# The order of the second norm's transposes and the attention weighting on TensorE, in two Swin blocks around a dynamic convolution pair

## The chip, the cores and the metric

The kernel runs on all 8 cores of one Trainium2 chip, each with its own 2 of the 16 images; the cores exchange nothing. The metric is the device time of the slowest core in microseconds (us). Each core has TensorE (PE, with its weight loads shown as PEld), VectorE (DVE), ScalarE (ACT), GpSimd (POOL) and the DMA queues of SyncE (SP). Each engine runs its own instructions in the order written, and waits on semaphores for the others. A difference of about 0.5% is what a measurement of this kernel can tell from none.

## The reference

Input x is 16 images of 56 x 56 pixels with 96 channels, all in float32. Four layers follow one another:

```
x = swin(x, window 8, shift 4)        # layer 0: 49 windows of 64 tokens an image
x = dynamic_conv(x); x = dynamic_conv(x)   # layers 1, 2
x = swin(x, window 7, shift 3)        # layer 3: 64 windows of 49 tokens an image

swin(x): xn = norm(x) * gamma + beta; roll, cut into windows
         q, k, v = xn @ qkv_w + qkv_b                # 6 heads of 16
         p = softmax(q k^T / 4 + bias + mask)        # per window and head
         x1 = x + unroll(p v) @ proj_w + proj_b
         return x1 + gelu(norm2(x1) @ w1 + b1) @ w2 + b2   # 384 hidden
dynamic_conv(x): masks by softmax over all pixels -> pooled features -> a 3x3 kernel
         per image (32 -> 32 channels) from a linear layer; project to 32, quick-gelu,
         convolve, quick-gelu, project to 96, add x
```

## The kernel before

Both Swin blocks are written by one function, `swin_block` (L298), called with the names "first" (layer 0) and "last" (layer 3). A tile is one window of both images of the core: 128 tokens in the first block, 98 in the last. Four tiles make a quad. The first block has 13 quads (12 of 4 tiles and one of 1), the last has 16.

The quads go through a software pipeline that is written out by hand. `swin_steps` calls a `step(k)` for each engine, with k from -3 to past the last quad, and each engine's `step` lists what it does in that step, for several quads at once. In step k of TensorE (L581), for quad k: transposes of the three slots of probabilities (`attend(k, s)`, L503), the weighting of the values with the transposed probabilities (`weigh(k, s)`, L516), the transposes of the attention's output (`att_transposed`, L527) and the projection (`project`, L537). For quad k+1: its key, value and query products and its scores (`score`, L491). For quad k-1: the transposes of the second norm's output (`xn2_transposed`, L546, whose matmuls are recorded at L425) and the three hidden matmuls (`hidden`, L550). For quad k-2: the second layer of the MLP (`mlp_out`, L570). For quad k+2: the transposes of the first norm's output.

In shape: `attend` is 12 transposes (4 for each of 3 slots), recorded at L512. `weigh` is 48 records at L522, 24 matmuls of 2 passes each, that use 128 rows and 64 columns (49 in the last block) of the array. `xn2_transposed` is 4 transposes over all 128 (98) rows and 96 columns. `score` is 48 records at L499 with 32 rows and 64 columns.

The other engines in step k that matter here:
- VectorE (L976): row maxima and bias additions of quad k; the sums and statistics of norm 1 for quad k+2 and of norm 2 for quad k-1 (`norm_stats`), after it has added the projection of quad k-1; placing finished windows into the image (first block); `v_copy`; `finish(k-2)`; `normalise2(k-1)` (L884), which makes what `xn2_transposed(k-1)` reads; then `attention_out(k)` (L937), which waits for all of `weigh(k)` and divides by the sums of the softmax; then `add_bias(k+1, 0)` (L924), which waits for `score(k+1)`.
- ScalarE (L726) copies transposes out of the accumulator banks and computes exp and gelu. Its order around the change: `prob_t_copy(k, 0..2)`, `query_copy(k+1)`, `xn2_t_copy(k-1)`, `gelu(k-1, 0)`, `att_t_copy(k)`.
- GpSimd subtracts maxima, computes inverse roots for both norms (L772), and normalises norm 1 (L803).

The bank of the second norm's transposes (`xn2_bank`, banks[1]) is also the bank of the first slot's probability transposes (`pt_bank[0]`), so those must have been copied out before it is written.

In step k = 9 of the first block the last block's bias tables are made as well: TensorE orders them with one matmul at the end of step 8 (L201), and VectorE adds the masks in four operations.

Of the kernel before, what the change touches and what calls it, by code (L numbers as in the profile page):

```python
# [22 lines left out]
SLOTS = HEADS // 2  # L23
# [274 lines left out]
def swin_block(nc, block, banks, name, weights, buffers, consts, x_in, image, y_out, later, before):  # L298
# [12 lines left out]
    FINAL = QUADS - 1  # L311
# [7 lines left out]
    def sem(label):  # L319
        return nc.alloc_semaphore(f"{name}_{label}")  # L320
# [64 lines left out]
    pt_done, pt_copied, av_done = sem("pt_done"), sem("pt_copied"), sem("av_done")  # L385
# [36 lines left out]
    def _(pe):  # L422
        def transpose_quad(out, tiles, rows, n):
            for t in range(n):
                last = pe.transpose(out[0:C, t * rows:(t + 1) * rows], tiles[:, t, :], ident[0:rows, 0:rows])  # L425
            return last
# [7 lines left out]
        def take_x(j):  # L434

            pe.wait_ge(x_cut, j + 1)
            if j == 0:
                pe.wait_ge(weights.folded, 3)
            if 0 < j < 4:
                pe.wait_ge(x_copied, j)  # L440
            for t in range(shape.tiles(j)):
                last = pe.transpose(x_ps[0:TOKENS, t, :], x_t[j % 2][:, t, :, :].rearrange("c i n -> c (i n)"),
                                    ident[0:C, 0:C])
            last.then_inc(x_taken, 1)

        def take_y(j):

            pe.wait_ge(y_done, j + 1)
            if j < FINAL:
                pe.wait_ge(gelu_done, 3 * (j + 1) + 2)  # L450
            else:
                pe.wait_ge(y_placed, j)
            transpose_quad(y_bank, y[j % 2], TOKENS, shape.tiles(j)).then_inc(y_taken, 1)

        def xn1_transposed(j):
            pe.wait_ge(xn1_done, j + 1)
            if j > 3:
                pe.wait_ge(y_done, j - 3)
            elif j == 1:
                pe.wait_ge(xn1_t_copied, 1)  # L460
            transpose_quad(xn1_bank, xn1, TOKENS, shape.tiles(j)).then_inc(xn1_t_done, 1)

        def key(j):
            n = shape.tiles(j)
            pe.wait_ge(xn1_t_copied, j + 1)
            if j > 0:
                pe.wait_ge(s_added, SLOTS * (j - 1) + 2)
            elif not from_image:
                pe.wait_ge(weights.folded, 1)
            pe.matmul(by_token(k_bank, n)[0:C], wqkv[:, C:2 * C], xn1_t[:, 0:n, :, 0:N],  # L470
                      start=True, stop=True).then_inc(k_done, 1)

        def query(j):
            n = shape.tiles(j)
            if j > 0:
                pe.wait_ge(s_added, SLOTS * j)
            pe.matmul(by_token(q_bank, n)[0:C], wqkv[:, 0:C], xn1_t[:, 0:n, :, 0:N],  # L477
                      start=True, stop=True).then_inc(q_done, 1)

        def value(j):  # L480
            if j > 2:
                pe.wait_ge(gelu_done, 3 * (j - 2))
            elif j > 0:
                pe.wait_ge(v_copied, j)
            for t in range(shape.tiles(j)):
                for img in range(2):
                    last = pe.matmul(v_ps[SLOT * img:SLOT * (img + 1), t, :, :, :].rearrange(  # L487
                        "p e s d -> p (e s d)"), xn1_t[:, t, img, :], wqkv[:, 2 * C:], start=True, stop=True)
            last.then_inc(v_done, 1)
# [13 lines left out]
        def attend(j, s):  # L503
            pe.wait_ge(exp_done, SLOTS * j + s + 1)
            if s == 0 and j > 0:
                pe.wait_ge(x1_done, j)
            elif s == 1 and j < FINAL:
                pe.wait_ge(k_copied, j + 2)
            elif s == 2 and j > 2 and to_image:
                pe.wait_ge(y_placed, j - 2)  # L510
            for t in range(shape.tiles(j)):
                last = pe.transpose(pt_bank[s][:, t * P:t * P + ROWS],  # L512
                                    prob[s][0:ROWS, t, :, :].rearrange("p e n -> p (e n)"), ident[0:ROWS, 0:ROWS])
            last.then_inc(pt_done, 1)
# [30 lines left out]

        def xn2_transposed(j):  # L546
            pe.wait_ge(xn2_done, j + 1)
            transpose_quad(xn2_bank, xn2, TOKENS, shape.tiles(j)).then_inc(xn2_t_done, 1)

        def hidden(j, i):  # L550
# [19 lines left out]
        def mlp_out(j):  # L570
            if j + 3 > FINAL:
                pe.wait_ge(y_done, j)
            for i in range(CHUNKS_OF_HIDDEN):
                pe.wait_ge(gelu_done, 3 * j + i + 1)
                for t in range(shape.tiles(j)):
                    for rows, tokens in halves(hid_t[:, i], t):
                        last = pe.matmul(mlp_ps[rows, t, :], tokens, w2[:, i, :], start=(i == t == 0),  # L577
                                         stop=(i == CHUNKS_OF_HIDDEN - 1), skip_group_check=True)
            last.then_inc(mlp_done, 1)

        def step(k):  # L581
            placed, earlier, prev, here, after, further, ahead = (
                0 <= k + n < QUADS for n in (-3, -2, -1, 0, 1, 2, 3))
            if k < 0 and not from_image:
                keep_warm(2, banks[1])
            if k == -1:
                before.wait_for_units(pe, GROUP + 1)
                before.wait_for_sums(pe, 4)
            if placed and to_image and k <= QUADS:
                take_y(k - 3)  # L590
            if after:
                key(k + 1)
                value(k + 1)
            if k == QUADS + 1 and to_image:
                take_y(k - 3)
                later.front_on_pe(pe, banks[4], 0)
            if earlier:
                mlp_out(k - 2)
            if k == QUADS + 1 and to_image:
                later.relu_on_pe(pe, banks[6], 1)  # L600
            if k == QUADS + 2 and to_image:
                take_y(k - 3)
                later.front_on_pe(pe, banks[1], 1)
                later.blocks_on_pe(pe, banks[0])
            if here:
                attend(k, 0)
            if k == -1:
                before.wait_for_units(pe, GROUP + 2)
            if after:
                query(k + 1)  # L610
            if ahead and from_image:
                take_x(k + 3)
            if k == -3:
                before.up_third(pe)
                before.sums(pe, 0)
            if k == -2:
                before.up_fourth(pe, (2, 3))
                before.sums(pe, 1)
            if k == -1 and from_image:
                xn1_transposed(k + 2)  # L620
            if here:
                attend(k, 1)
                attend(k, 2)
                for s in range(SLOTS):
                    weigh(k, s)
            if prev:
                xn2_transposed(k - 1)
            if k == QUADS and to_image:
                pe.wait_ge(y_placed, UPPER_PLACED)
                later.relu_on_pe(pe, banks[6], 0)  # L630
            if k == -1:
                before.wait_for_units(pe, GROUP + 4)
                if not from_image:
                    weights.order_rel(pe, banks[4])
                    weights.fold_beta2(pe, banks[6])
            if after:
                score(k + 1)
            if k == -1 and from_image:

                pe.matmul(o_bank[:, :], ones[:, 0:P], ones[:, :], start=True, stop=True)  # L640
            if prev:
                hidden(k - 1, 0)
            if here:
                att_transposed(k)
            if prev:
                hidden(k - 1, 1)
            if further and (k != -1 or not from_image):
                xn1_transposed(k + 2)
            if k == -2:
                before.up_fourth(pe, (0, 1))  # L650
            if prev:
                hidden(k - 1, 2)
            if here:
                project(k)
            if k == MASKS_AT:
                later.order_rel(pe, banks[6])

        def keep_warm(n, free):


            for _ in range(n):
                pe.matmul(free[:, 0:WARM], ones[:, 0:P], ones[:, 0:WARM], start=True, stop=True)

        if not from_image:
            pe.wait_ge(consts.cleared, 2)
            keep_warm(2, banks[1])
            weights.fold_beta1(pe, banks[0])
        swin_steps(shape, step)

    @block.scalar  # L670
# [1211 lines left out]
```

## Time and profile before

| | us |
|---|---|
| median of 3 runs | 485.27 (484.13 to 486.1) |
| the profiled execution | 485.33 |
| its span on the slowest core (0) | 483.3 |
| spans of the 8 cores | 478.6 to 483.3 |
| busy: TensorE / weight loads | 451.7 (93%) / 316.0 (65%) |
| busy: VectorE / ScalarE / GpSimd | 353.3 (73%) / 313.1 (65%) / 287.0 (59%) |
| mean granted TensorE clock, core 0 | 0.986 |
| TensorE's share of the chain that ended last | 78% |
| VectorE's share of that chain | 11% |

The span runs from the first to the last instruction of a core; the time of an execution also holds about 2 us around it. The chain that ended last is followed back from the last instruction, at each step to what released it. A matmul's end in the records is modelled, so neighbouring groups of matmuls overlap by some hundredths of a microsecond. The granted clock is the share of TensorE's full 2.4 GHz that it was given; 0.5 is 1.2 GHz. On core 0 it is at full speed but for short stretches near 21, near 195 and from 472 us on. The first block ends at about 206 us, the convolutions lie between, and the last block's steps with attention start at about 283 us.

### The profile page before, as it was taken

To read this page: it belongs to the slowest core of one execution; us is meant where nothing else is said; L and a number is where in the kernel's file an instruction comes from. 1 tells how busy PE (TensorE), PEld (TensorE's weight loads), DVE (VectorE), ACT (ScalarE), POOL (GpSimd) and SP (SyncE) were. 2 spreads that over 40 slices of the span, in tenths; PEclk is the share of its full clock that TensorE was granted. 3 is DMA by queue.
4 is the path that set the end of the run, shared out by engine and by line. 5 is a ranking of instruction groups with operands and counts; after the bars stand their busy time and mean duration, and the time that the engine had idled before them with its cause. 6 is when DMAs were issued, how large, how long until landed. Compare 5 with 4: busy or idle time off the path is not lost.

```text
span 483.3 us, 15674 instructions; the slowest of 8 cores (478.6 to 483.3 us)
## 1 busy us (share of the span) xinstructions
PE 451.7 (93%) x6451; PEld 316.0 (65%) x6451; DVE 353.3 (73%) x1252; ACT 313.1 (65%) x538; POOL 287.0 (59%) x413
## 2 busy tenths in 40 slices
PE   6789999999997999898988988999999999999986
PEld 4366677767675676544343466777777777777764
DVE  7878777897749877224543899888888888888851
ACT  1367777778775777463352366777777777778851
POOL 5558688755545642145094469777777777766320
PEclk9899999999999999899999999999999999999997
DMA  6414800000000000034061000000000000000000
GB/s 137 131 13 89 176 6 3 1 3 1 1 3 3 1 3 2 1 91 120 5 171 37 1 3 1 15 14 16 14 14 16 14 15 14 15 14 17 14 14 25
DMA packets 15322, 14.93 MB, mean 31 GB/s; under 512 B 10160, under 2 KB 14036, under 8 KB 14932
## 3 DMA queue, kind: packets, MB, share of 16 engines
q1 hardware_dynamic: 11884, 11.08, 9.2%
q0 software_dynamic: 1536, 2.50, 2.1%
q8 instruction: 51, 0.84, 0.7%
q10 hardware_dynamic: 1832, 0.37, 0.5%
q14 instruction: 19, 0.16, 0.1%
HBM read 6.38 MB, written 2.41 MB: 18 GB/s over the span
## 4 chain that ended last, share of the span: by engine, by line
PE 78%; DVE 11%; POOL 4%; issue 3%; ACT 1%; DMA 1%; ACTq 0%; POOLq 0%; DVEq 0%
PE bank L567 15%; PE bank L577 11%; PE bank L522 6%; PE bank L425 6%; PE bank L512 6%; PE bank L499 5%; PE bank L487 4%; PE bank L543 4%; PE bank L470 4%; PE bank L477 4%; PE bank L1585 3%; PE bank L534 2%; PE bank L1185 2%; POOL last_rstd L772 1%; PE bank L1415 1%
## 5 line engine op out<-in xcount | busy, mean ns | idle before, releaser
L780 POOL TENSOR_TENSOR first_prob<-first_prob,first_row_max 128x512 f32<-128x512 f32 (+1 forms) x39 | 38.7, 993 | 41.5 <-DVE first_row_max L934 41.2
L780 POOL TENSOR_TENSOR last_prob<-last_prob,last_row_max 128x392 f32<-128x392 f32 x48 | 40.7, 851 | 23.4 <-DVE last_row_max L934 23.4
L772 POOL TENSOR_TENSOR last_rstd<-last_moments,minus_half 98x8 f32<-98x8 f32 (+1 forms) x19 | 27.7, 1457 | 36.9 <-DVE last_moments L880 36.9
L567 PE MATMUL bank<-last_xn_t,last_w 128*128 128x392 f32 x96 | 43.1, 539 | 1.2 <-ACT last_xn_t L673 1.2
L772 POOL TENSOR_TENSOR first_rstd<-first_moments,minus_half 128x8 f32<-128x8 f32 (+2 forms) x17 | 22.2, 1308 | 34.9 <-DVE first_moments L880 34.9
L567 PE MATMUL bank<-first_xn_t,first_w 128*128 128x512 f32 (+1 forms) x78 | 40.3, 608 | 1.0 <-ACT first_xn_t L673 1.0
L803 POOL TENSOR_SCALAR last_xn<-last_x_all,last_moments,last_rstd 98x96 f32<-98x96 f32 x56 | 39.9, 722 | 1.5
L1686 POOL DMA_DIRECT2D conv_down<-conv_front x48 | 23.7, 503 | 27.0 <-ACT conv_front L1210 26.8
L577 PE MATMUL bank<-last_w,last_hid_t 128*98 128x96 f32 x384 | 37.4, 254 | 0.0
L577 PEld LDWEIGHTS bank<-last_w,last_hid_t 128*98 128x98 f32 x384 | 35.2, 169 | 2.2 <-issue 0.7
L724 ACT ACT_TABLE_LOAD x27 | 34.6, 1283 | 0.5
L673 ACT ACTIVATE last_prob_t<-bank 128x392 f32<-128x392 f32 x48 | 22.2, 502 | 19.6 <-PE bank L512 19.6
L803 POOL TENSOR_SCALAR first_xn<-first_x_all,first_moments,first_rstd 128x96 f32<-128x96 f32 x49 | 33.9, 703 | 1.4
L704 ACT ACT_TABLE_LOAD x26 | 33.4, 1283 | 0.5
L673 ACT ACTIVATE first_prob_t<-bank 128x512 f32<-128x512 f32 (+1 forms) x39 | 21.0, 571 | 16.9 <-PE bank L512 16.6
L928 DVE TENSOR_TENSOR first_prob<-bank,first_rel 128x512 f32<-128x512 f32 (+3 forms) x45 | 25.8, 585 | 6.2 <-PE bank L499 6.1
L928 DVE TENSOR_TENSOR last_prob<-bank,last_rel 128x392 f32<-128x392 f32 (+2 forms) x54 | 27.3, 514 | 3.5 <-PE bank L499 3.5
L673 ACT ACTIVATE first_xn_t<-bank 96x512 f32<-96x512 f32 (+1 forms) x26 | 14.7, 565 | 23.3 <-PE bank L425 23.3
L724 ACT ACTIVATE last_hid_t<-bank 128x392 f32<-128x392 f32 x48 | 23.9, 497 | 7.3 <-PE bank L567 3.7
L673 ACT ACTIVATE last_xn_t<-bank 96x392 f32<-96x392 f32 x32 | 15.8, 494 | 19.6 <-PE bank L425 19.5
L934 DVE TENSOR_REDUCE last_row_max<-last_prob 128x8 f32<-128x392 f32 x48 | 26.9, 561 | 1.7
L724 ACT ACTIVATE first_hid_t<-bank 128x512 f32<-128x512 f32 (+1 forms) x39 | 22.1, 573 | 9.0 <-PE bank L567 8.8
(225 smaller groups left out, 1177.4 us busy)
## 6 DMA issues: line engine op xcount, KB each, us to landing
conv_down<-conv_front SPq DMA_DIRECT2D x48, 50.8 KB, 2.5
conv_down<-conv_front POOLq DMA_DIRECT2D x48, 50.8 KB, 2.2
conv_w_hyper<-L_Wh SPq DMA_DIRECT2D x2, 1188.0 KB, 11.3
y<-last_y SPq DMA_DIRECT2D x16, 147.0 KB
first_x_all<-x SPq DMA_DIRECT2D x1, 1392.0 KB, 8.0
first_x_all<-x SPq DMA_DIRECT2D x1, 768.0 KB, 6.6
first_w<-L_w ACTq DMA_DIRECT2D x2, 144.0 KB
last_w<-L_w SPq DMA_DIRECT2D x2, 144.0 KB
```

The costliest lines, as they stand in the source:

```text
L425: last = pe.transpose(out[0:C, t * rows:(t + 1) * rows], tiles[:, t, :], ident[0:rows, 0:rows])
L512: last = pe.transpose(pt_bank[s][:, t * P:t * P + ROWS], prob[s][0:ROWS, t, :, :].rearrange("p e n -> p (e n)"), ident[0:ROWS, 0:ROWS])
L522: last = pe.matmul(out_ps[SLOT * img:SLOT * img + N, t, 2 * s:2 * s + 2, :], prob_t[s][:, t, img, 0:N], v_pair[j % 2][:, t, img, s, :], st ...
L567: pe.matmul(by_token(h_bank[i], n), w1[:, i * P:(i + 1) * P], xn2_t[:, 0:n, :, :], start=True, stop=True).then_inc(h_done, 1)
L577: last = pe.matmul(mlp_ps[rows, t, :], tokens, w2[:, i, :], start=(i == t == 0), stop=(i == CHUNKS_OF_HIDDEN - 1), skip_group_check=True)
L673: return act.activation(dst, src, ACT.Copy, scale=scale)
L704: act.activation(probs, probs, ACT.Exp).then_inc(exp_done, 1)
L724: act.activation(hid_t[:, i, 0:n], by_token(h_bank[i], n), ACT.Gelu).then_inc(gelu_done, 1)
L772: last = pool.tensor_tensor(rstd[:, norms, 0:n], moments[:, 5, norms, 0:n], minus_half[0:TOKENS, norms, 0:n], ALU.pow)
L780: pool.tensor_tensor(logits, logits, row_max[:, s, 0:2 * n].unsqueeze(2).to_broadcast([P, 2 * n, N]), ALU.subtract).then_inc(sub_done, 1)
L803: last = pool.tensor_scalar(xn1[:, t, :], tokens_of(j)[:, t, :], moments[:, 3, 0, t:t + 1], rstd[:, 0, t:t + 1], ALU.subtract, ALU.mult)
L928: last = dve.tensor_tensor(prob[s][:, a:b, :, 0:N], scores[s][:, a:b, :, 0:N], bias, ALU.add)
```

## The change

In TensorE's `step`, the transposes of norm 2 for quad k-1 are moved from behind the weighting of quad k to ahead of it. They are given a second wait: for the copy of the first slot of quad k's transposed probabilities out of the bank that both use. For the last quad there is no such copy, and no wait. Nothing changes in the other engines' programs.

```
@@ xn2_transposed @@
             pe.wait_ge(xn2_done, j + 1)
+            if j < FINAL:
+                pe.wait_ge(pt_copied, SLOTS * (j + 1) + 1)
             transpose_quad(xn2_bank, xn2, TOKENS, shape.tiles(j)).then_inc(xn2_t_done, 1)
@@ step @@
             if here:
                 attend(k, 1)
                 attend(k, 2)
+            if prev:
+                xn2_transposed(k - 1)
+            if here:
                 for s in range(SLOTS):
                     weigh(k, s)
-            if prev:
-                xn2_transposed(k - 1)
             if k == QUADS and to_image:
```

The order of TensorE in a middle step is thus, before: attend 1, attend 2, weigh, xn2_transposed(k-1), score(k+1), hidden; and after: attend 1, attend 2, xn2_transposed(k-1), weigh, score(k+1), hidden. Both parts exist together in steps 1 to 12 of the first block and 1 to 15 of the last.

## Rows read from the trace of the kernel before

Buffer numbers are left out in the tile names. `x8` is the number of instructions merged in a row, and a bracket at the end is the idle time of the engine ahead of the row and what ended it.

**Rows 1.** Waits of TensorE, longest first: total us, times, longest us.

```profile
PE bank L470 <- DVE first_prob L928: 5.6, 2, 2.8
PE bank L425 <- DVE last_xn L887: 3.3, 2, 2.3
PE bank L425 <- DVE first_xn L887: 1.6, 3, 0.7
```

**Rows 2.** TensorE, a full step of the first block: start, us, engine, line, tiles.

```profile
107.88 1.04 PE L512 MATMUL bank<-ident,first_prob 128*128 128x128 f32 x8
108.85 1.59 PE L522 MATMUL bank<-first_v_pair,first_prob_t 128*64 128x34 f32 x48
110.38 0.64 PE L425 MATMUL bank<-ident,first_xn 128*96 128x128 f32 x4
110.95 1.12 PE L499 MATMUL bank<-first_k_t,first_q_t 32*64 32x128 f32 x48
```

**Rows 3.** VectorE, the same step and the bias of the step before.

```profile
98.00 0.76 DVE L928 TENSOR_TENSOR first_prob<-bank,first_rel 128x256 f32<-128x256 f32 x2 [0.57 <-PE bank L499]
...
107.64 1.08 DVE L887 TENSOR_SCALAR first_xn<-first_x_all,first_moments,first_rstd 128x96 f32<-128x96 f32 x4
...
110.49 0.31 DVE L940 RECIPROCAL first_inv_sum<-bank 128x24 f32<-128x24 f32 x1 [1.77 <-PE bank L522]
110.83 0.75 DVE L943 TENSOR_TENSOR first_att<-bank,first_inv_sum 128x96 f32<-128x96 f32 x4
112.15 0.69 DVE L928 TENSOR_TENSOR first_prob<-bank,first_rel 128x512 f32<-128x512 f32 x1 [0.57 <-PE bank L499]
```

**Rows 4.** A full step of the last block, TensorE, then VectorE.

```profile
355.59 0.94 PE L512 MATMUL bank<-ident,last_prob 113*128 113x113 f32 x8
356.46 1.29 PE L522 MATMUL bank<-last_v_pair,last_prob_t 128*49 128x34 f32 x48
357.69 0.54 PE L425 MATMUL bank<-ident,last_xn 98*96 98x98 f32 x4
358.16 0.96 PE L499 MATMUL bank<-last_k_t,last_q_t 32*64 32x98 f32 x48
...
347.07 0.57 DVE L928 TENSOR_TENSOR last_prob<-bank,last_rel 128x392 f32<-128x392 f32 x1 [0.27 <-PE bank L499]
...
354.99 1.07 DVE L887 TENSOR_SCALAR last_xn<-last_x_all,last_moments,last_rstd 98x96 f32<-98x96 f32 x4
...
359.16 0.57 DVE L928 TENSOR_TENSOR last_prob<-bank,last_rel 128x392 f32<-128x392 f32 x1 [0.27 <-PE bank L499]
```

**Rows 5.** First block, step k = 1.

```profile
38.26 1.07 DVE L887 TENSOR_SCALAR first_xn<-first_x_all,first_moments,first_rstd 128x96 f32<-128x96 f32 x4 [0.40 <-POOL first_rstd L772]
...
39.39 0.64 PE L425 MATMUL bank<-ident,first_xn 128*96 128x128 f32 x4 [0.51 <-DVE first_xn L887]
```

**Rows 6.** First block, steps k = 8, 9 and 11.

```profile
136.20 1.10 DVE L887 TENSOR_SCALAR first_xn<-first_x_all,first_moments,first_rstd 128x96 f32<-128x96 f32 x4
...
157.75 0.64 PE L425 MATMUL bank<-ident,first_xn 128*96 128x128 f32 x4 [0.73 <-DVE first_xn L887]
...
181.45 1.04 PE L512 MATMUL bank<-ident,first_prob 128*128 128x128 f32 x8
...
182.19 1.04 DVE L887 TENSOR_SCALAR first_xn<-first_x_all,first_moments,first_rstd 128x96 f32<-128x96 f32 x4
...
185.26 1.13 PE L567 MATMUL bank<-first_xn_t,first_w 128*128 128x512 f32 x2 [0.29 <-ACT first_xn_t L673]
```

**Rows 7.** Last block, steps k = 1 and 15.

```profile
297.22 0.54 PE L425 MATMUL bank<-ident,last_xn 98*96 98x98 f32 x4 [0.95 <-DVE last_xn L887]
...
463.03 0.54 PE L425 MATMUL bank<-ident,last_xn 98*96 98x98 f32 x4
...
464.92 0.55 PE L534 MATMUL bank<-ident,last_att 113*96 113x113 f32 x4
```

**Rows 8.** Core 1: window, us, busy of PE, PEld, DVE, ACT, POOL, granted clock, DMA.

```profile
144.00:156.00 12.00, 9.18 (x90) 5.95 (x86) 10.64 (x38) 5.11 (x8) 5.95 (x6) 0.86 0.01 3
```

More of the change, by code:

```diff
@@ L547, in xn2_transposed @@
             pe.wait_ge(xn2_done, j + 1)
+            if j < FINAL:
+                pe.wait_ge(pt_copied, SLOTS * (j + 1) + 1)
             transpose_quad(xn2_bank, xn2, TOKENS, shape.tiles(j)).then_inc(xn2_t_done, 1)
@@ L623, in step @@
                 attend(k, 2)
+            if prev:
+                xn2_transposed(k - 1)
+            if here:
                 for s in range(SLOTS):
                     weigh(k, s)
-            if prev:
-                xn2_transposed(k - 1)
             if k == QUADS and to_image:
```

## The prediction

> **What bounds the kernel now.** The page's busy shares were read first (93% TensorE, 73% VectorE), then the list of TensorE's waits, then one period of each attention block in order of time, then each step in which the second norm is late. The waits are few: of TensorE's idle time, 1.6 us in 3 places of the first block and 3.3 us in 2 of the last go to the second norm's transposes, waiting for VectorE's normalisation (L887) [rows 1]. Between them TensorE is gapless in both blocks: in a full step each group of matmuls starts about 0.07 us ahead of the modelled end of the one before (107.88 + 1.04 = 108.92, the weighting starts at 108.85; 108.85 + 1.59 = 110.44, the transposes start at 110.38) [rows 2, 4]. So the seams are all that a new order can save there. VectorE stands close behind: in the same step of the first block it has normalised at 107.64 + 1.08 = 108.72, idles 1.77 us until the weighting's end, divides (110.49 to 111.58), idles 0.57 us until the scores, and starts adding the bias at 112.15 [rows 3].
>
> **The change in a full step, first block.** Instructions are the same; nothing is added but a wait for the first copied slot of the probabilities, a copy that ScalarE ends before the last transposes of the step begin, so it costs nothing (if it did bind, it would be behind a transpose of the same slot, under 1 us once a step). What moves are 4 transposes, ahead of 48 weighting matmuls. Today: 8 transposes, weighting, 4 transposes, scores. Four transposes that follow others cost (1.04 - 0.64)/4 = 0.10 to 0.11 each, 0.43 in all. The weighting so starts at 108.85 + 0.43 = 109.28. It takes 110.38 - 108.85 = 1.53 to the start of what follows it, so if the new boundary from weighting to scores is like the old ones the scores start at 110.81 to 110.82 and not at 110.95: 0.13 us saved a step. If that boundary were no seam at all, the scores could start when the last weighting matmul is issued (its record is about 0.22 long, of which 0.07 is already overlapped): 0.13 more. The lower end is a loss: the new boundary could cost more than any of today's, bounded by the longest record in it, 0.27 of a transpose, less the 0.07: 0.20 more, a step 0.07 slower. No row speaks for that. Last block: (0.94 - 0.54)/4 = 0.10 a transpose, weighting at 356.46 + 0.39 = 356.85, scores 1.23 later at 358.08, not 358.16: 0.08 to 0.09 a step, twice that without a seam [rows 4]. I take 0.13 and 0.09.
> The Trainium skill (TensorEngine Tiling (Array Packing), Key Properties) says that a change of the tiling mode, not just of the tile, drains TensorE. By it the order loses one of the four drains, but the weighting (128 rows by 64 columns) and the scores (32 by 64) are still two modes, so the smaller saving holds. The rows agree in that each boundary between shapes shows the same 0.07 us overlap; no row of before shows these two shapes side by side.
>
> **Does VectorE keep up?** The transposes of norm 2 now come right after the last attention transposes: their slot is 0.09 ahead of today's start of the weighting (108.85 - 0.09 = 108.76: the last of the 8 starts one transpose of 0.27 before 108.92, and the next could start 0.11 after it). VectorE's result is usable 0.05 to 0.06 after its end (38.26 + 1.07 = 39.33, the transposes at 39.39; 0.05 below) [rows 5], so at 108.77: just on time [rows 3]. The weighting now ends 0.43 later, at 110.87; the division runs from 110.92 to 112.01 (0.05 + 1.09), the scores release the bias at 112.15 - 0.13 = 112.02. From a bias to the next normalised quad VectorE needs 108.72 - 98.00 = 10.72: 112.02 + 10.72 + 0.05 = 122.79 against the next slot at 108.76 + 14.15 - 0.13 = 122.78 (14.15 is the distance of two steps, 112.15 - 98.00). Level, with nothing to spare. In the last block: slot 356.37, ready at 354.99 + 1.07 + 0.05 = 356.11. There the division ends at 359.28, 0.12 after today's bias start [rows 4]; from bias to normalised 356.06 - 347.07 = 8.99 gives 368.27 + 0.05 against a next slot of 356.37 + 12.09 - 0.09 = 368.37 (12.09 is the distance of two steps, 359.16 - 347.07). On time by 0.05. So full steps gain.
>
> **Where the norm is late.** TensorE's instructions wait in order. Today, where the normalisation is late, the weighting has been done by then, and after the transposes only the scores wait: they start 0.57 after the transposes (first block), 0.47 (last). In the new order the weighting waits too, and the scores start 0.57 + 1.53 = 2.10 after the late transposes (last: 0.47 + 1.23 = 1.70). Behind them hang the bias, the hidden layer and everything after; behind the weighting hang the division, the bias and the whole VectorE chain that makes the next norm. So each step in which the transposes already wait loses 1.53 us in the first block, 1.23 in the last. Where the norm arrives a time L after the new slot, but before the old place, the step loses L + 0.04 - 0.13 (0.04: four transposes from a standing start take 0.57 to the weighting, 0.43 + 0.09 in stride).
> First block, steps k = 1 to 12:
> - k = 1: the transposes wait until 39.39 today [rows 5]: +1.53.
> - k = 2, 3, 4, 5, 7: on time (an edge of about 0.1 where VectorE's part is the shorter one), 5 x 0.13 = -0.65. k = 6 is the step of rows 3, late by 0.01: -0.08.
> - k = 8: ready 136.20 + 1.10 + 0.05 = 137.35, slot 108.76 + 2 x 14.15 = 137.06 (k = 8 comes two after k = 6), L = 0.29 to 0.30: +0.21. k = 10 is of the same pattern with L = 0.25: +0.16 [rows 6].
> - k = 9: they wait until 157.75 today [rows 6]: +1.53.
> - k = 11: ready 182.19 + 1.04 + 0.05 = 183.28, slot 181.45 + 0.87 = 182.32, L = 0.96: +0.87; but the hidden layer's 0.29 wait for the copy of these transposes goes, as the copy now lies beside the weighting: about -0.3 [rows 6].
> - k = 12: no scores follow, and the third wait of rows 1 is there: 0.
> Sum +3.27.
> Last block, k = 1 to 15:
> - k = 1: they wait until 297.22 today [rows 7]: +1.23.
> - k = 2 to 11: 10 x 0.09 = -0.90.
> - k = 12 to 14: windows at the image's edge, where VectorE adds the bias in more pieces and TensorE has less to do from k = 13 on. VectorE's chain then decides, and it starts 0.12 + 0.09 = 0.21 later against TensorE's new schedule, of which the margin above has left 0.05. No row stands for it: at best each gains the 0.09, at worst each loses the 0.21. I take +0.09 each, near the worse end as the margin is so thin: +0.26, and the bias chain enters k = 15 another 0.20 late.
> - k = 15: the transposes wait until 463.03; no scores follow, but the attention's own transposes, today at 464.92 behind the hidden layer, now need weighting (0.47 + 1.29), division (0.05 + 1.09) and a hand-over (0.05) after 463.03: 465.98, +1.06. They lead to the projection and the last quad's chain, which ends the kernel [rows 7].
> Sum +1.85.
> Together +5.1 us. The profiled execution took 485.33 us (span 483.3 and 2.0 around it), 0.06 from the median 485.27 of three, so the time follows as 485.3 + 5.1 = 490.4 us. Nothing between the two blocks hides the first sum: the convolutions start from the last placed quads. The ends of the unknown: no seam at the new boundary gives up to 7 x 0.13 + 10 x 0.09 = 1.8 us back (VectorE allows less in the last block, 0.05 a step); and no gain at all in full steps costs 1.6 us more.
>
> **Rivals.**
> (a) Faster. The delays are taken in by later waits and only the seams count: 12 x 0.13 + 15 x 0.09 = 2.9 us, 482.4 us. For it: TensorE waits 5.6 us for VectorE's bias in 2 places, 2.8 us of it in one step of the first block [rows 1], and a delayed TensorE would wait less. Against it: VectorE there is itself released by TensorE's matmul for the last block's bias tables, so both shift together; and after k = 1 no wait of TensorE is left up to k = 8. It decides if the sum of what is swallowed exceeds 5.1 us. Chance 0.06.
> (b) A part is swallowed: the two 1.53 us losses pass only half, or VectorE's chain catches up in the steps after, where it has the idle time of rows 3. About 487.2 us. Against it: TensorE, not VectorE, is gapless there. Chance 0.13.
> (c) The clock falls in the new gaps. In the late steps TensorE now idles about 2 us at once. The page's clock row shows no fall on core 0 at its 2.8 us wait (144 to 156 us); on core 1 the same stretch has a granted clock of 0.86, part of it at 1.2 GHz instead of 2.4 [rows 8]: 0.14 x 12 = 1.7 us of clock. One or two such falls more on the slowest core: 492.5 us. Chance 0.16.
> (d) My own forecast, 490.4, with 488.7 to 491.8 of its own: 0.65.
>
> **How the numbers follow.** Half a per cent, 2.4 us, is about what a measurement of this kernel tells from no change. Slower than 487.7 are (d), (c) and a sixth of (b): 0.83; within it the rest of (b), 0.11; faster (a), 0.06. The range for 8 in 10 leaves out (a), half of (b) and the end of (c): 487.4 to 493.0 us.
>
> **What would show it.** In the changed profile the waits of the transposes for L887 grow from 4.9 us to over 10 us, at k = 1, 9, 11 of the first block and 1, 15 of the last, and behind each stands the weighting, no longer ahead. In a full step the scores follow the weighting 1.5 us after its start, and the period is 14.01 us (now 14.15) and 12.00 (now 12.09). It is wrong if the late steps show the scores at their old distance of 0.57 from the transposes, if the last block's full steps got longer than 12.1 us (VectorE the bound), or if the first block's end is later by less than 2 us.

## The result, and the profile after

The changed kernel takes 493.87 us (median of 6, 491.7 to 494.4) against 485.39 us (median of 6), so it is slower by 8.5 us; the ratio of the means is 1.0169, 95% interval 1.0142 to 1.0197. Medians are of all executions, ratios of the fast ones alone: one of before took 555.3 us and is not in its mean. The forecast was 5.1 us and a range up to 493.0. The sign and the place of the schedule's loss were right. The size was not: in the experiments below the schedule accounts for 4.2 us, and the other 4.3, by difference, are TensorE's clock.

The profiled execution took 491.7 us, the fastest of the six. The page of its slowest core, 4 (busy us and share of the span of TensorE; granted clock in 40 slices; shares of the chain that ended last):

```profile
PE 454.6 (93%) x6451; PEld 320.2 (65%) x6451; DVE 352.2 (72%) x1252; ACT 310.6 (63%) x538; POOL 286.8 (59%) x413
PEclk9897999999998999999999998999999999999988
PE 74%; DVE 16%; POOL 5%; issue 3%; ACT 1%; POOLq 0%; ACTq 0%; DVEq 0%
```

VectorE's share of the chain went from 11% to 16%, TensorE's from 78% to 74%: in the late steps the chain now runs through the norm. Its waits (total, times, longest), which answer to [rows 1]:

```profile
PE bank L425 <- DVE last_xn L890: 6.0, 3, 2.3
PE bank L470 <- DVE first_prob L931: 5.6, 2, 2.8
PE bank L425 <- DVE first_xn L890: 4.8, 4, 2.0
```

The waits for the normalisation were 3.3 and 1.6 us in all and are now 6.0 and 4.8, 10.8 together. The two waits for the bias (5.6 us) are as they were: nothing of the delay was swallowed there.

A full step of the first block, TensorE and then VectorE (answers to [rows 2, 3], the same step k = 6):

```profile
111.79 1.04 PE L512 MATMUL bank<-ident,first_prob 128*128 128x128 f32 x8
112.68 0.64 PE L425 MATMUL bank<-ident,first_xn 128*96 128x128 f32 x4
113.25 1.59 PE L522 MATMUL bank<-first_v_pair,first_prob_t 128*64 128x34 f32 x48
114.77 1.12 PE L499 MATMUL bank<-first_k_t,first_q_t 32*64 32x128 f32 x48
...
111.55 1.07 DVE L890 TENSOR_SCALAR first_xn<-first_x_all,first_moments,first_rstd 128x96 f32<-128x96 f32 x4
114.89 0.31 DVE L943 RECIPROCAL first_inv_sum<-bank 128x24 f32<-128x24 f32 x1 [2.27 <-PE bank L522]
115.23 0.75 DVE L946 TENSOR_TENSOR first_att<-bank,first_inv_sum 128x96 f32<-128x96 f32 x4
115.98 0.69 DVE L931 TENSOR_TENSOR first_prob<-bank,first_rel 128x512 f32<-128x512 f32 x1
```

From the 8 transposes to the scores it was 110.95 - 107.88 = 3.07 us and is 114.77 - 111.79 = 2.98; the norm's result comes 0.06 ahead of the transposes (112.62 against 112.68), so this is the one step that is just late, as said. VectorE's bias follows the division without a gap (0.57 us of idle before, none now). In steps that are on time the full 0.13 is saved: the period is 14.01 us.

In the last block:

```profile
374.91 0.50 PE L425 MATMUL bank<-ident,last_xn 98*96 98x98 f32 x4
375.35 1.29 PE L522 MATMUL bank<-last_v_pair,last_prob_t 128*49 128x34 f32 x48
376.57 0.96 PE L499 MATMUL bank<-last_k_t,last_q_t 32*64 32x98 f32 x48
```

Here the four transposes take 0.50 us in place of 0.54 [rows 4], and the weighting starts 0.44 after them instead of the scores 0.47 after.

### The profile page after: what moved, and what is told of

The parts are those of the page before. It is cut to its first block, busy times and chain, and to the rows that moved or that the text cites. A ratio compares the mean times of both kernels' runs of the same rounds, so it can differ in the third digit from the quotient of the medians.

```text
span 489.8 us, 15701 instructions; the slowest of 8 cores (482.1 to 489.8 us)
## 1 busy us (share of the span) xinstructions
PE 454.6 (93%) x6451; PEld 320.2 (65%) x6451; DVE 352.2 (72%) x1252; ACT 310.6 (63%) x538; POOL 286.8 (59%) x413
## 4 chain that ended last, share of the span: by engine, by line
PE 74%; DVE 16%; POOL 5%; issue 3%; ACT 1%; POOLq 0%; ACTq 0%; DVEq 0%
PE bank L569 14%; PE bank L579 9%; PE bank L522 8%; PE bank L425 5%; PE bank L512 5%; PE bank L499 5%; PE bank L543 4%; PE bank L487 4%; PE bank L470 3%; PE bank L477 3%; PE bank L1588 3%; PE bank L534 2%; PE bank L1188 2%; POOL last_rstd L775 1%; DVE first_row_max L937 1%
## 5 line engine op out<-in xcount | busy, mean ns | idle before, releaser
L569 PE MATMUL bank<-last_xn_t,last_w 128*128 128x392 f32 x96 | 44.4, 554 | 0.6 <-ACT last_xn_t L676 0.6
L943 DVE RECIPROCAL first_inv_sum<-bank 128x24 f32<-128x24 f32 (+1 forms) x13 | 3.9, 298 | 32.2 <-PE bank L522 32.2
L579 PE MATMUL bank<-first_w,first_hid_t 128*64 128x96 f32 x588 | 26.7, 247 | 0.0
```

Of the source, the lines that this page charges most:

```text
L569: pe.matmul(by_token(h_bank[i], n), w1[:, i * P:(i + 1) * P], xn2_t[:, 0:n, :, :], start=True, stop=True).then_inc(h_done, 1)
```

## Where the time went

The late step k = 1 of the first block, first on core 7, then on core 4 (start, us; the bracket is the idle time ahead and what ended it):

```profile
37.24 0.64 PE L425 MATMUL bank<-ident,first_xn 128*96 128x128 f32 x4 [2.03 <-DVE first_xn L890]
37.81 1.59 PE L522 MATMUL bank<-first_v_pair,first_prob_t 128*64 128x34 f32 x48
39.34 1.12 PE L499 MATMUL bank<-first_k_t,first_q_t 32*64 32x128 f32 x48
```

```profile
36.82 1.04 PE L512 MATMUL bank<-ident,first_prob 128*128 128x128 f32 x8
39.88 0.81 PE L425 MATMUL bank<-ident,first_xn 128*96 128x128 f32 x4 [2.02 <-DVE first_xn L890]
40.62 2.78 PE L522 MATMUL bank<-first_v_pair,first_prob_t 128*64 128x34 f32 x48
43.33 1.99 PE L499 MATMUL bank<-first_k_t,first_q_t 32*64 32x128 f32 x48
```

On both cores TensorE stands idle for 2.0 us where it was 0.5 [rows 5], and the scores start after the weighting. On core 7 that is 39.34 - 37.24 = 2.10 us after the transposes, as forecast. On core 4 it is 3.45 us, because right behind the gap the matmuls run at half speed: the weighting takes 2.78 us, not 1.59. The gap does not stand alone: 2.3 us of work ahead of it there is another, of 1.2 us, which the kernel before has too. The granted clock says the same as the matmuls. Three stretches of core 4, behind gaps of TensorE of 2.02, 2.17 and 1.45 us (window, length, busy us of the five rows, granted clock, DMA):

```profile
40.00:47.00 7.00, 7.00 (x102) 5.21 (x103) 2.60 (x8) 1.88 (x2) 4.45 (x12) 0.52 0.88 207
303.00:307.00 4.00, 4.00 (x72) 2.93 (x68) 2.84 (x9) 1.31 (x2) 2.77 (x7) 0.57 0.02 4
470.00:474.00 4.00, 4.00 (x33) 2.66 (x30) 1.06 (x5) 2.13 (x3) 0.00 (x0) 0.57 0.00 0
```

0.52 and 0.57 mean almost the whole stretch at 1.2 GHz. Which core is hit, and for how long, differs from execution to execution, but the time is that of the slowest of eight, so it takes the bad draw. In this trace seven of the eight cores had a fall behind one of the two gaps at k = 1, and core 4 behind both; only core 7, the fastest (482.1 us), had none. Against the same steps at full clock (e10 below) cores 1, 4 and 6, the three slowest, lost 4.8, 4.6 and 4.8 us there. In the profiled executions, one of each kernel, the number of cores with the clock at its lower level was (the last 4 us of a core, where its work ends, left out):

| near | 20 us | 40 | 150 to 160 | 195 to 203 | 300 | 466 on |
|---|---|---|---|---|---|---|
| before | 8 | 0 | 6 | 2 | 0 | 4 |
| after | 4 | 3 | 8 | 1 | 5 | 6 |
| e4 (k = 1 only) | 8 | 7 | 8 | 0 | 8 | 7 |
| e3 (after, gaps at k = 1 filled) | 5 | 0 | 8 | 3 | 0 | 8 |

## The experiments

Theory A: the order saves its seams in full steps, and loses where the weighting waits for a late norm; on top, the gaps so made at k = 1 let the clock fall (A1). Rivals: the order itself costs in every step (B); the clock falls come from the order in full steps (C), or from elsewhere, or the extra loss is no clock matter (A2).

**e1, the new order only where the norm is ready.**

```
+        def early(k):
+            return 2 <= k <= (7 if to_image else 14)
...
-            if prev:
+            if prev and early(k):
                 xn2_transposed(k - 1)
             if here:
                 ... weigh(k, s) ...
+            if prev and not early(k):
+                xn2_transposed(k - 1)
```

> The new order only in the steps whose norm is ready in time (first block k = 2 to 7, last block k = 2 to 14), the old order in all others. Theory A (the order itself saves its seams, all of the loss is the weighting waiting behind a late norm, plus clock falls in the new gaps): no new gap, so no more clock falls than before; 6 full steps of the first block save 0.13 each less 0.06, ten of the last 0.13 each, k = 12 to 14 0.11 together: 485.4 - 2.1 = 483.3 us. Rival B (the new order makes steps dearer for all, by VectorE's later division): 485.4 or above, steps of the last block not under 12.05 us. Rival C (the clock falls of the changed kernel come from the order in full steps, not from the gaps): 487 or above, with more low-clock windows than before.

Measured: 482.63 us, ratio 0.9937 (0.9925 to 0.9949), 3.0 us under before. From the start of one quad's scores to the next, steps 2 to 8 of the first block take 97.85 us in its best cores (before 98.62), steps 2 to 11 of the last 119.60 (120.93), steps 12 to 14 take 35.51 (35.61); the other steps are unchanged where the clock held. It was 0.7 us better than expected. B falls: the order in full steps is a gain. So does C: the time is below before, and no core fell near 40 or 300 us. The clock did fall on all 8 cores near 470 us, where it fell on 4 in before, behind a gap of 2.35 us that both kernels have.

**e2, the old order with the new wait.**

```
                 attend(k, 2)
+                if prev:
+                    pe.wait_ge(xn2_done, k)
                 for s in range(SLOTS):
                     weigh(k, s)
```

> The order of before, with one added wait: the weighting waits until the second norm is done; the transposes stay behind it. Theory A: the late steps lose what they lose in the changed kernel (1.53 at k = 1 and k = 9 of the first block, about 1.0 at k = 11, 0.5 at k = 8 and 10 together, 1.22 at k = 1 and about 1.2 at k = 15 of the last) and no full step saves anything: about 6.0 us without clock falls, and with the clock falls of the changed kernel 485.4 + 6.0 + 4 = 495 us. Rival B (the loss is from the order of TensorE's instructions and not from the wait): 486 us or less.

Measured: 499.11 us, ratio 1.0278 (1.025 to 1.0306). Core 6 at k = 1:

```profile
39.55 2.65 PE L522 MATMUL bank<-first_v_pair,first_prob_t 128*64 128x34 f32 x48 [2.03 <-DVE first_xn L889]
42.12 1.09 PE L425 MATMUL bank<-ident,first_xn 128*96 128x128 f32 x4
43.14 2.00 PE L499 MATMUL bank<-first_k_t,first_q_t 32*64 32x128 f32 x48
```

The same 2.03 us of idle, now ahead of the weighting, and the same half-speed matmuls behind it. The wait, not the order, makes the loss. The time is 4 us above the expectation; the granted clock of its cores is 0.965 to 0.983, lower than in the changed kernel (0.972 to 0.993), with stretches at the lower level on 6 of 8 cores near 40 and on 6 near 300 us.

**e4, the new order only at k = 1** (the function of e1 with `k == 1`).

> The new order only at k = 1 of both blocks, the old order in all other steps. By the schedule alone this loses 1.53 + 1.22 = 2.75 us: 488.2 us. Theory A1 (these two gaps bring the clock falls): about 3 to 4 us more on the slowest core, 491.5 us, with falls near 40 or 299 us on most cores. Rival A2: 488.2 us and the falls of before.

Measured: 494.55 us, ratio 1.0172 (1.0148 to 1.0196): as much as the whole change, from two of its 27 steps. Two stretches of core 0:

```profile
40.00:47.00 7.00, 6.87 (x102) 5.33 (x103) 2.49 (x9) 1.88 (x2) 4.60 (x11) 0.54 1.03 239
303.00:310.00 7.00, 7.00 (x101) 5.17 (x97) 4.91 (x15) 2.98 (x5) 5.14 (x10) 0.53 0.01 2
```

On core 0, k = 1 and steps 2 to 8 of the first block together take 114.70 us where the schedule alone needs 12.99 + 98.62 = 111.61, and the same stretch of the last block takes 135.99 against 11.90 + 120.93 = 132.83: about 3.1 us for each of the two falls. It was 3.1 in 9 of the 15 falls of the eight cores; the others cost 1.5 to 4.8. A1 was right in kind; I expected 3 to 4 us for both, and it was 6.

**e3, the changed kernel with its two gaps at k = 1 filled.**

```
         def xn2_transposed(j):
+            if j == 0:
+                pe.wait_ge(pt_copied, SLOTS + 1)
+                keep_warm(4, banks[1])     # 4 matmuls of 256 columns, results unused
             pe.wait_ge(xn2_done, j + 1)
```

> The changed kernel with 4 matmuls of 256 columns, whose results nobody reads, ahead of the second norm's transposes at k = 1 of both blocks: they fill some 1.7 us of the 2 us that TensorE idles there. Theory A1 (4.3 of the 8.5 us are clock falls that these two gaps bring): the falls near 40 and near 299 us go, the time falls to about 490 us, with the span of undisturbed cores unchanged at 482 to 486. Rival A2 (the clock falls belong to other stretches, or the extra is no clock matter): 493.9 us as the changed kernel, within 1 us.

Measured: 490.87 us, ratio 1.0124 (1.0096 to 1.0153). Core 7 at k = 1:

```profile
36.80 1.89 PE L668 MATMUL bank<-ones 128*128 128x256 f32 x8
39.00 0.64 PE L425 MATMUL bank<-ident,first_xn 128*96 128x128 f32 x4 [0.31 <-DVE first_xn L893]
39.57 1.59 PE L522 MATMUL bank<-first_v_pair,first_prob_t 128*64 128x34 f32 x48
```

The transposes start as late as before, but the weighting behind them runs in 1.59 us, on all 8 cores, and the falls near 40 and 300 us are gone. The same useful work, with 8 more matmuls, is 3.0 us faster. A2 falls.

**e5, e4 with the same filling.**

> As e4 (the new order only at k = 1 of both blocks), with the 4 idle matmuls of 256 columns in each of the two gaps. Theory A1 (of the 9.0 us that e4 lost, 2.75 are the schedule and the rest clock falls that its gaps start): the falls near 40 and 299 us go and the time is 485.5 + 2.75 = 488.3 us. Rival A2 (e4's loss is schedule that the segments do not show): 494 us as e4.

Measured: 487.67 us, ratio 1.0048 (1.0029 to 1.0067): 2.3 us above before, where the two late steps alone should cost 2.75. Of e4's 9.0 us, 6.9 were clock.

**e7, before with its own three largest gaps after the start filled, and e6, e1 with the same.**

```
+            if k == 0 and not from_image:
+                keep_warm(5, banks[1])
+            if k == MASKS_AT + 1 and to_image:
+                keep_warm(6, banks[4])
             if after:
                 key(k + 1)
...
         def xn2_transposed(j):
+            if j == FINAL and not to_image:
+                keep_warm(5, banks[4])
```

> The kernel before, with idle matmuls in the three largest gaps that it has itself: 5 at the start of step 0 of the first block (its 2.8 us wait at 18.5 us), 6 at the start of step 9 (the 2.8 us wait at 146 us), 5 ahead of the last transposes of norm 2 (the 2.35 us wait at 469.6 us). If clock falls follow such gaps, the falls near 21, 148 or 195, and 471 us become rarer: about 1 us saved at the start, 0.5 at step 9, 1.5 to 2.9 in the tail of the slowest core: 485.5 - 3.5 = 482 us. If they do not, 485.5 us.

> e1 (the new order only where the norm is ready) with the idle matmuls of e7. Both gains are independent by theory A: 482.6 - 3.5 = 479.1 us. If the clock does not follow the gaps: 482.6 us.

Measured: e7 482.48 us, ratio 0.9943 (0.9925 to 0.9961), as expected. e6 481.71 us, ratio 0.9929 (0.9901 to 0.9957), where 479.1 was expected: the two gains did not add. In both traces TensorE pauses once near 55 us with no releaser. Core 0 of e6:

```profile
52.82 1.09 PE L499 MATMUL bank<-first_k_t,first_q_t 32*64 32x128 f32 x40
55.32 0.45 PE L499 MATMUL bank<-first_k_t,first_q_t 32*64 32x128 f32 x8 [1.41 <-issue]
```

The pause stands in the middle of one group of matmuls that had begun. Before shows 0.5 and 0.7 us of such a pause on two cores, 0 and 7, between two groups; in e7 and e6 the kernel's start is quicker, and all 8 cores pause, for 0.6 to 1.6 us. Steps 2 to 8 lose 1.0 to 2.0 us by it, and 3.3 to 3.7 on the five cores of the two traces where the clock fell behind the pause.

**e9, the changed kernel with five gaps filled** (those of e3 and e7).

> The changed kernel with idle matmuls in five gaps: the two at k = 1 (as e3) and the three of e7. Theory A1: of its 8.5 us, about 4.1 are the schedule (the sum of its undisturbed segments against those of before) and 4.4 clock falls. With the clock held on both sides the difference to e7 is the schedule alone: 482.5 + 4.1 = 486.6 us. If more of the loss were schedule, it would stay at 489 us or above.

Measured: 492.21 us, ratio 1.0158 (1.0135 to 1.0181): a miss of 5.6 us, hardly better than the changed kernel. The gaps at k = 1 no longer cost, but the clock now fell elsewhere. Core 6, two stretches:

```profile
56.00:60.00 4.00, 4.00 (x24) 2.12 (x12) 3.33 (x6) 1.17 (x2) 1.67 (x2) 0.57 0.27 60
162.00:169.00 7.00, 7.00 (x63) 4.29 (x62) 5.17 (x12) 2.06 (x4) 2.92 (x3) 0.52 0.01 2
```

The first is behind the pause near 55 us (1.9 us on this core), the second behind k = 9's gap (2.26 us), which I had left open. Six cores also fell near 200 us, where it was one in the changed kernel; on core 6 that is behind the 1.03 us gap of k = 11. Core 1, which had no fall until its last 3 us, has a span of 480.4 us; core 6 has 490.2.

**e8, e6 with the two large weight loads of the convolutions issued later.**

```
         later.load(sp)
+        if to_image:
+            sp.wait_ge(xn2_done, 6)
+            later.conv.load_hyper(sp)    # 2 x 1188 KB, taken out of later.load
```

> e6 with the two large weight loads of the convolutions (1188 KB each) issued behind all others, after 6 quads have had their second norm done, when the DMA queues are idle. The traces show TensorE idle for 0.5 to 1.8 us once near 55 us with no releaser, while these loads keep the queues about 90% busy. Theory D (that pause is TensorE's instruction stream waiting behind the loads): the pause goes, steps 2 to 8 of the first block take 97.9 us as in the best cores of e1, not 99 to 101.5, and the time is 481.7 - 1.5 = 480.2 us. Rival E (the pause has another cause): 481.7 us, the pause stays near 55 us.

Measured: 477.73 us, ratio 0.9845 (0.9826 to 0.9864). Core 1:

```profile
49.90 1.59 PE L525 MATMUL bank<-first_v_pair,first_prob_t 128*64 128x34 f32 x48
51.42 1.12 PE L502 MATMUL bank<-first_k_t,first_q_t 32*64 32x128 f32 x48
...
50.00:60.00 10.00, 10.00 (x172) 7.04 (x174) 8.19 (x30) 8.37 (x14) 5.03 (x6) 1.00 0.04 7
```

The scores run through, TensorE is busy for all of 50 to 60 us, and the DMA share there is 0.04 (0.71 on core 0 of e6). Steps 2 to 8 take 97.85 us on 7 of 8 cores. The pause belongs to these loads. That it is TensorE's instructions that wait behind them fits, but is argued: the trace shows only that nothing else released it. This is the fastest version, 7.3 us under before in its own comparison.

**e11 and e10, both orders with clock and loads put right.** e11 is e7 with the later loads. e10 is the changed order with the later loads, the gaps of e9, and 4 idle matmuls at k = 9, 2 at k = 11 and 12 of the first block, 3 at k = 15 of the last.

> The order of before, with the idle matmuls of e7 and the two large loads issued later as in e8: before without its clock falls and without the pause near 55 us. By its segments 477.7 (e8) plus what e8's order saved (0.76 + 1.33 + 0.11 = 2.2): 479.9 us.

> The changed order with the same loads issued later and idle matmuls in all its larger gaps: those of e9, and 4 at k = 9, 2 at k = 11 and k = 12 of the first block, 3 at k = 15 of the last. Theory A1 (the schedule of the change is 4.1 us, the rest of its 8.5 us are clock falls and the pause, which in e9 only moved on to the gaps that had not been filled, near 56, 160, 200 and 468 us): e11 + 4.1 = 484.0 us, with few falls. If the changed order has a further cost that neither the clock nor the segments show: 486 us or more.

Measured: e11 479.91 us, ratio 0.9897 (0.9881 to 0.9913); e10 482.94 us, ratio 0.9951 (0.9935 to 0.9967). The medians of the two dies, e11 and then e10:

```profile
die 0 (median of its cores): 476.2 us, clock 1.000
die 1 (median of its cores): 476.5 us, clock 1.000
```

```profile
die 0 (median of its cores): 480.6 us, clock 1.000
die 1 (median of its cores): 480.6 us, clock 1.000
```

In these two executions the clock is at its upper level but for the last 3 us at most, and all cores of a kernel agree within 1.5 us. By these spans the schedule of the change costs 4.2 us. The medians of the times differ by 3.0 alone, and the granted clocks say why: the slowest core of e11 had 0.993 to 0.996, so some fall was left, in five of its six executions, and that of e10 had 1.000 in five of six. Over all cores whose clock was 0.999 or more, 40 in either kernel, the median span is 476.3 us in e11 and 480.35 in e10, 4.1 apart. From before to e11 are 5.3 us, from after to e10 10.9 us: that is what clock falls and the pause cost in each, less the 1 us or so that e11 still has of it. e8 against e11 is the opposite case, the new order only where it pays: 2.2 us faster.

## Why the prediction was right and wrong

In e11 and e10 each term can be read by itself. Distances between the starts of the scores of successive quads, median of 8 cores, in us; "step k" ends where the scores of quad k+1 start. What lies ahead of the first row, and step 0 of the last block, differ by less than 0.05. The idle matmuls and the later loads add nothing to the differences: in the traces of before and after themselves the least time of any core is within 0.07 us of the two columns in every row.

| stretch | e11 | e10 | difference | forecast |
|---|---|---|---|---|
| first block, k = 1 | 11.47 | 12.99 | +1.52 | +1.53 |
| k = 2 to 8 | 98.62 | 98.07 | -0.55 | -0.52 |
| k = 9 | 19.09 | 20.61 | +1.52 | +1.53 |
| k = 10, 11 | 26.19 | 27.23 | +1.04 | +1.03 |
| from there to the last block | 92.54 | 92.18 | -0.36 | -0.3 |
| last block, k = 1 | 10.68 | 11.90 | +1.22 | +1.23 |
| k = 2 to 11 | 120.93 | 119.60 | -1.33 | -0.90 |
| k = 12 to 14 | 35.61 | 35.49 | -0.12 | +0.26 |
| k = 15 to the end | 26.23 | 27.47 | +1.24 | +1.26 |
| sum | | | +4.18 | +5.12 |

- **Late steps.** "The weighting waits too, the scores start 2.10 after the late transposes": right at k = 1 and 9 of the first block and k = 1 and 15 of the last, to 0.02 us. The steps in which the norm is only somewhat late came out as well, on core 0: k = 6 at -0.07 (forecast -0.08), k = 8 at +0.21 (+0.21), k = 10 at +0.16 (+0.16), k = 11 at +0.87 (+0.87). e2 shows that the wait alone does it.
- **Seams.** The new boundary from weighting to scores is a seam like the others: 1.52 to 1.53 us from the weighting's start to the scores' in the first block. The Trainium skill (TensorEngine Tiling (Array Packing), Key Properties) has a change of tiling mode drain the engine; the trace of after agrees, for with no seam there the step would have saved 0.26 by the forecast (0.28 by its own terms, as 0.22 - 0.07 is 0.15 and not 0.13), and it saved 0.13.
- **Last block's full steps: mis-sized.** I took 0.09 a step, from the pace of the attention's transposes (0.10 each, 113 columns). Those of the norm have 98 and start 0.084 to 0.088 us apart in e10; the step saves 0.133 (11.96 us, not 12.00). VectorE kept up with 11.96.
- **k = 12 to 14: wrong sign.** I let VectorE's chain decide there and counted a loss of 0.26 near the worse bound. It was a gain of 0.12 (k = 12 at -0.06, 13 at +0.10, 14 at -0.13 on core 0).
- **Nothing hides the loss.** Right: the two waits for the bias stayed at 5.6 us, and the stretch between the blocks kept its length but for the 0.36. Rivals (a) and (b) fall.
- **The clock: the step that failed.** The forecast added the schedule's 5.1 us to a run whose clock stays as it was. Rival (c) had the mechanism, a fall behind the new gaps, but with a chance of 0.16 and 2.1 us on top. What happened: the schedule cost 4.2 us, 0.9 less than forecast, and the clock the other 4.3 of the 8.5. The two errors had opposite signs; with the schedule exact the time would still have been missed. e4 and e5 show the clock's part alone: 6.9 us at the two steps k = 1. The price of one fall was too small (1.7 us from the mean clock of one stretch; e4 shows 1.5 to 4.8, and 3.1 in most), and their number too: I took core 0, whose clock held through its 2.8 us wait, as the likely case, though [rows 8] showed another core falling at the same wait, and in the whole trace 6 of 8 cores did. With eight cores and the slowest one counted, the fall was the likely case.

What stays open: why the same 2.0 us gap is followed by a fall on 3 of 8 cores in one kernel and on 7 in another, with one trace of each; and what TensorE waits for in the pause near 55 us. The pause has no part in the slowest cores of the changed kernel's trace: cores 1, 4 and 6 show none over 0.4 us, only 2, 3 and 5 do (0.8 to 1.3).

## What to carry to other kernels

Moving an instruction ahead of others on an in-order engine moves its wait ahead of them too; what it gains in steps where the input is ready, 0.13 us each here, one late step gives back twelvefold. So apply such an order step by step, by the slack read from the trace: that made the same edit a gain of 3.0 us (e1). And count a gap of 2 us on TensorE with its clock behind it, on the worst of the cores: filling such gaps with matmuls whose results nobody reads saved 3.0 us in e3 and 2.9 in e7. Filling some of them can leave the falls to the others, as e9 did.

## What the runs showed of the hardware

- A TensorE gap of 2.0 us, with one of 1.2 us some 2.3 us of work ahead of it, was enough for the lower clock level behind it on 7 of 8 cores near 40 us in e4, and on 3 of 8 in the changed kernel. A fall cost 1.5 to 4.8 us, 3.1 in 9 of the 15 of e4. With the gap filled up to the last 0.3 us, no core fell there (e3, e5).
- Falls also stood behind gaps of 1.45 us (core 4 of the changed kernel, near 470 us) and 1.03 us (core 6 of e9, near 203 us), while core 0 of before went through 2.8 us near 147 us without one until 195 us.
- Clock falls moved: with some gaps filled, others were followed by a fall more often (e9: near 200 us on 6 of 8 cores, for 1 of 8), so the kernel was only 1.7 us faster. With four more gaps filled and the two loads moved it had none but in the last 3 us (e10); which of the two did how much of this was not separated.
- While the DMA queues were busy with two large loads among others (0.71 of 50 to 60 us on core 0 of e6, 0.89 on core 0 of before), TensorE paused 0.5 to 1.9 us with nothing to release it, in e6, e7 and e9 inside a running group of matmuls; with the loads moved away the pause was gone (e8, e10, e11), and with it the 1.0 to 2.0 us that it had cost in steps 2 to 8, or up to 3.7 where the clock fell behind it.
